# Attention block on one core: probabilities transposed by VectorE squares and on-chip transfers

**Trace summary.** The page is one execution under the profiler, slowest core; times in us unless marked ns, Lnnn a source line. Parts: engine busy times, 40 slices in busy tenths (PEclk is TensorE's granted clock), DMA queues, the critical chain, the costliest instruction groups (busy, mean ns, idle before and its releaser), DMA issues.

```text
span 3354.3 us, 50290 instructions
## 1 busy us (share of the span) xinstructions
PE 3319.7 (99%) x16960; PEld 2780.8 (83%) x16960; DVE 2155.5 (64%) x3285; ACT 1553.8 (46%) x2574; POOL 535.5 (16%) x490
## 2 busy tenths in 40 slices
PE   7999999999999999999999999999999999999999
PEld 6888888888888888888888888888888888888887
DVE  6666657666566665666656666666665657656665
ACT  4544535445444444444444444444544445445443
POOL 3111201112111121111112111120111211112111
PEclk9999999999999999999999999999999999999999
DMA  3011020100101001020010200102001020010101
GB/s 113 1 42 36 4 74 1 54 24 10 67 1 69 9 18 59 1 77 1 26 52 1 77 1 26 52 1 77 1 26 52 1 77 1 26 52 1 51 1 38
DMA packets 47280, 109.04 MB, mean 33 GB/s; under 512 B 5344, under 2 KB 5344, under 8 KB 46816
## 3 DMA queue, kind: packets, MB, share of 16 engines
q1 hardware_dynamic: 46800, 104.88, 8.9%
q10 hardware_dynamic: 144, 0.01, 0.0%
HBM read 71.32 MB, written 33.55 MB: 31 GB/s over the span
## 4 chain that ended last, share of the span: by engine, by line
PE 97%; issue 2%; DVE 1%; POOL 1%; ACT 0%; DMA 0%; DVEq 0%; POOLq 0%; ACTq 0%
PE bank L676 41%; PE attended L676 21%; PE ring L676 19%; PE ring L817 10%; PE ring L836 3%; PE bank L698 1%; PE ring L698 1%; DVE rows L604 0%; DVE vt L593 0%; POOL x_in L350 0%; POOL wo_lo L366 0%; DVE bn L503 0%; DMA vec<-vectors_dram 0%; POOL w_lo L366 0%; PE bank L703 0%
## 5 line engine op out<-in xcount | busy, mean ns | idle before, releaser
L589 DVE TENSOR_TENSOR turned_lo<-ring,turned_hi 128x512 fp32r<-128x512 f32 x1024 | 676.1, 687 | 402.5 <-ACT turned_hi L424 335.8
L424 ACT ACTIVATE turned_hi<-ring 128x512 fp32r<-128x512 f32 x1024 | 595.0, 600 | 635.2 <-PE ring L836 372.4
L357 POOL TENSOR_SCALAR probs<-probs,row_scale 128x1024 f32<-128x1024 f32 x384 | 433.6, 1129 | 2573.6 <-DVE row_scale L546 2573.5
L440 ACT ACTIVATE probs<-bank,neg_max 128x1024 f32<-128x1024 f32 x512 | 572.1, 1117 | 523.1 <-DVE neg_max L540 518.4
L540 DVE TENSOR_REDUCE neg_max<-bank 128x1 f32<-128x1024 f32 x512 | 627.3, 1225 | 77.7 <-PE bank L676 38.7
L676 PE MATMUL attended<-turned_hi,v_hi 128*128 128x512 f32 x1024 | 454.6, 444 | 0.0
L817 PEld LDWEIGHTS ring<-ident,probs 128*128 128x128 f32 x3072 | 375.1, 141 | 81.3
L817 PE MATMUL ring<-ident,probs 128*128 128x128 f32 x3072 | 439.9, 272 | 0.0
L676 PE MATMUL attended<-turned_lo,v_hi 128*128 128x512 f32 x1024 | 402.6, 393 | 0.0
L676 PE MATMUL attended<-turned_hi,v_lo 128*128 128x512 f32 x1024 | 401.8, 392 | 0.0
L676 PE MATMUL bank<-k_hi,q_hi 128*128 128x512 f32 x1024 | 398.5, 389 | 0.6 <-ACT probs L440 0.6
(11 more groups left out here) (80 smaller groups left out, 4364.6 us busy)
## 6 DMA issues: line engine op xcount, KB each, us to landing
x_in<-x_dram SPq DMA_DIRECT2D x64, 512.0 KB, 6.7
rows<-x_dram SPq DMA_DIRECT2D x128, 256.0 KB, 3.8
out_dram<-rows SPq DMA_DIRECT2D x128, 256.0 KB, 2.0
probs<-w_qkv_dram SPq DMA_DIRECT2D x4, 768.0 KB, 6.9
rows<-w_out_dram SPq DMA_DIRECT2D x1, 1024.0 KB, 8.3
vec<-vectors_dram ACTq DMA_DIRECT2D x1, 12.0 KB, 3.9
```

The source lines that it names most:

```text
L357: pool.tensor_scalar(probs[:, t, :], probs[:, t, :], row_scale[:, t:t + 1], 1.0, ALU.mult, ALU.mult).then_inc(probs_ready, 1)
L424: act.activation(pair_of(step)[0], psum(step, n), ACT.Copy).then_inc(done, 1)
L440: act.activation(probs[:, t, :], bank[:, s:s + 2, :].rearrange("p b n -> p (b n)"), ACT.Exp, bias=neg_max[:, t:t + 1], accum_out=row_sum[: ...
L589: dve.tensor_tensor(lo, psum, hi.bitcast(F32), ALU.subtract).then_inc(free, 1)
```

**Starting point.**

- time, median of 3 runs: 3356.23 us (3355.61 to 3356.31)
- span of the profiled execution: 3354.3 us
- TensorE busy: 3319.7 us, 99%
- VectorE busy: 2155.5 us, 64%
- ScalarE busy: 1553.8 us, 46%
- GpSimd busy: 535.5 us, 16%
- DMA, mean over the span: 33 GB/s

**Task.**

```python
mean = jnp.mean(x, axis=(1, 2, 3), keepdims=True)
var = jnp.var(x, axis=(1, 2, 3), keepdims=True)
y = (x - mean) / jnp.sqrt(var + EPS)
y = y * gn_weight[None, :, None, None] + gn_bias[None, :, None, None]
y = y.reshape(b, c, s).transpose(0, 2, 1)
q, k, v = jnp.split(y @ qkv_w.T + qkv_b, 3, axis=-1)
q, k, v = (heads(q), heads(k), heads(v))
attn = jax.nn.softmax(jnp.einsum('bhqd,bhkd->bhqk', q, k) * scale, axis=-1)
o = jnp.einsum('bhqk,bhkd->bhqd', attn, v)
o = o.transpose(0, 2, 1, 3).reshape(b, s, c) @ out_w.T + out_b
return x + o.transpose(0, 2, 1).reshape(b, c, h, w)
```

**Patch.** VectorE transposes each scaled tile of probabilities in squares of 32 by 32, in one instruction, into "blocks". Then 32 transfers a unit, each of 32 partitions by 4 keys' blocks by 512 bytes, carry the squares from SBUF to their partitions in "turned". ScalarE takes the high part of "turned" and GpSimd subtracts it in place, two key blocks at a time. The columns of "turned", and so of the attended product, stand in block order, and the copies out of PSUM put them in query order. GpSimd scales all four tiles. Scores run one unit ahead: while a unit is attended, the next one is scored and turned. Split weights go to HBM at the start, and SBUF holds those of two heads; each head's are loaded again for every image. All other results use the ring of three PSUM banks, and the four others hold scores alone. Shown are the new parts; the old ones are in the kernel above.

```diff
-        w_hi = sb("w_hi", [P, HEADS, 3, CC, D], F32R)
-        w_lo = sb("w_lo", [P, HEADS, 3, CC, D], F32R)
+        w_now = sb("w_now", [P, 2, 2, PIECE], F32R)
...
-        turned_hi = sb("turned_hi", [P, HI_SLOTS, HALF], F32R)
-        turned_lo = sb("turned_lo", [P, RING, HALF], F32R)
+        blocks = sb("blocks", [P, KEYS, GROUPS, P])
+        turned = sb("turned", [P, KEYS, HALF], F32R)
+        turned_hi = sb("turned_hi", [P, KEYS, HALF], F32R)
...
         @block.sync
+            def move_blocks(i, n):
+                for a in range(GROUPS):
+                    for g in range(GROUPS):
+                        sp.dma_start(
+                            turned[g * SQ:(g + 1) * SQ, i * 4:(i + 1) * 4, a * P:(a + 1) * P].bitcast(F32),
+                            blocks[a * SQ:(a + 1) * SQ, i * 4:(i + 1) * 4, g, :],
+                        ).then_inc(turned_landed[i][n % 2], DMA_DONE)
...
+            def load_weights(h, free_at):
+                sp.wait_ge(ring_ready, free_at)
+                sp.dma_start(w_now[:, h % 2, :, :].rearrange("p a n -> p (a n)").bitcast(F32),
+                             w_split[h % HEADS].rearrange("p a n -> p (a n)").bitcast(F32)
+                             ).then_inc(w_loaded[h % 2], DMA_DONE)
...
+                for n in range(1, UNITS + 1):
+                    if n == UNITS:
+                        for m in range(CC):
+                            store(m, 0)
+                    if n < UNITS or not last:
+                        sp.wait_ge(blocks_ready, TILES * UNITS * b + TILES * (n + 1))
+                        sp.sem_inc(sp_turn, 1)
+                        sp.wait_ge(attend_done, PAIRS * (UNITS * b + n - 1) + 2)
+                        move_blocks(0, n)
+                    if n == UNITS:
+                        for m in range(CC):
+                            load_rows(m, 0)
+                    if n < UNITS or not last:
+                        sp.wait_ge(attend_done, PAIRS * (UNITS * b + n))
+                        move_blocks(1, n)
+                    if n == 2:
+                        load_weights(3, place.count(("q", 1, 1)))
+                    if n in (4, 6) and not last:
+                        load_weights(n // 2 + 2, place.count(("q", n // 2, 1)))
...
         @block.gpsimd
+            def low_part(unit, i):
+                pool.wait_ge(hi_ready, PAIRS * unit + i + 1)
+                pair = slice(2 * i, 2 * i + 2)
+                pool.tensor_tensor(turned[:, pair, :], turned[:, pair, :].bitcast(F32),
+                                   turned_hi[:, pair, :].bitcast(F32), ALU.subtract).then_inc(lo_ready, 1)
...
         @block.scalar
+            def high_part(b, n, i):
+                act.wait_ge(turned_landed[i // 2][n % 2], landed_by(b, n))
+                pair = slice(2 * i, 2 * i + 2)
+                act.activation(turned_hi[:, pair, :], turned[:, pair, :].bitcast(F32), ACT.Copy).then_inc(hi_ready, 1)
...
         @block.vector
+            def turn(unit, t):
+                dve.wait_ge(probs_ready, TILES * unit + t + 1)
+                dve.transpose(
+                    blocks[:, :, :, t * SQ:(t + 1) * SQ].rearrange("p k g j -> p (k g) j"),
+                    probs[:, t, :].rearrange("p (b j) -> p b j", j=SQ),
+                ).then_inc(blocks_ready, 1)
+
+            def moved(b, n):
+                for i in range(2):
+                    dve.wait_ge(turned_landed[i][n % 2], landed_by(b, n))
...
+                for s in range(1, UNITS + 1):
+                    ahead = UNITS * b + s + 1
...
+                    if scored:
+                        maximum(ahead, 2)
+                        maximum(ahead, 3)
+                        inverse(ahead, 2)
+                        inverse(ahead, 3)
...
+                    if scored:
+                        moved(b, s)
+                        turn(ahead, 0)
+                    if results:
+                        finish(place, results.pop(0), b)
+                    if scored:
+                        turn(ahead, 1)
+                        turn(ahead, 2)
+                    if results:
+                        finish(place, results.pop(0), b)
+                    if scored:
+                        turn(ahead, 3)
+                    for result in results:
+                        finish(place, result, b)
...
         @block.tensor
-                def turn(c):
-
-                    where = ring_bank()
...
-                    for t in range(TILES):
-                        done = nc.tensor.transpose(where[:, t * P:(t + 1) * P], probs[:, t, c * P:(c + 1) * P],
-                                                   ident[:, :])
-                    done.then_inc(ring_ready, 1)
...
+            def attend(unit, i):
+                pe.wait_ge(hi_ready, PAIRS * unit + i + 1)
+                pe.wait_ge(lo_ready, PAIRS * unit + i + 1)
+                product(attended[:, :], lambda c: (v_hi[:, c, :], v_lo[:, c, :]),
+                        lambda c: (turned_hi[:, c, :], turned[:, c, :]), KEYS,
+                        2 * PASSES * i, 2 * PASSES * (i + 1)).then_inc(attend_done, 1)
...
+                for result in segment(0, last):
+                    fill(result)
+                attend_pairs(0, 0)
+                begin_scores(2)
+                for s in range(1, UNITS + 1):
+                    results = list(segment(s, last))
+                    attend_pairs(s - 1, 2)
+                    while results and results[0][0] == "tv":
+                        fill(results.pop(0))
+                    if s < UNITS - 1 or not last:
+                        scores(UNITS * b + s + 1, 2)
+                        scores(UNITS * b + s + 1, 3)
+                    for result in results:
+                        fill(result)
+                    if s < UNITS:
+                        attend_pairs(s, 0)
+                        if s < UNITS - 2 or not last:
+                            begin_scores(s + 2)
```

More of the change, by code:

```diff
@@ L42 @@
 RING = 3
-HI_SLOTS = 4
 BN = 6
+PASSES = 3
+PIECE = 3 * CC * D
+QUERY = CC * D
+SCALE = float(D) ** -0.5
+DMA_DONE = 16
+HALF_LANDED = DMA_DONE * GROUPS * GROUPS
 GAMMA, BETA, QKV_B, OUT_B = 0, CC, 2 * CC, 2 * CC + 3 * HEADS
 VECTORS = OUT_B + CC
[L51 to L64, removed]
@@ L67, in in_ring @@
[L67 to L99, removed]
@@ L102, in results @@
[L102 to L140, removed]
+NEXT = HEADS
+FIRST_RESULTS = [("mean", 0, 0), ("variance", 0, 0), ("k", 0, 0), ("k", 0, 1), ("q", 0, 0),
+                 ("vt", 0, 0), ("vt", 0, 1), ("q", 0, 1), ("tv", 0, 0), ("tv", 0, 1)]
+def segment(s, last):
+    h = s // 2
+    if last and s >= 6:
+        return {6: [("tv", 3, 0), ("tv", 3, 1)], 7: [("project", 0, m) for m in range(CC)],
+                8: [("project", 1, m) for m in range(CC)]}[s]
+    keys = [("k", h + 1, 0), ("k", h + 1, 1), ("q", h + 1, 0)]
+    turned = [("tv", h, 0), ("tv", h, 1)]
+    if s == 0:
+        return keys
+    if s == 8:
+        return turned + [("project", 1, m) for m in range(CC)]
+    if s % 2 == 0:
+        return turned + ([("variance", 0, 0)] if s == 4 and not last else []) + keys
+    mean = [("mean", 0, 0)] if s == 3 and not last else []
+    queries = [("vt", h + 1, 0), ("vt", h + 1, 1), ("q", h + 1, 1)]
+    return mean + queries + ([("project", 0, m) for m in range(CC)] if s == 7 else [])
@@ new lines, in in_order, with two_parts, __init__, count @@
+def in_order(last):
+    return [r for s in range(9) for r in segment(s, last)]
+def two_parts(result):
+    return result[0] in ("q", "k", "tv")
+START_N = len(FIRST_RESULTS)
+START_HI = sum(map(two_parts, FIRST_RESULTS))
+BATCH_N = len(in_order(False))
+BATCH_HI = sum(map(two_parts, in_order(False)))
+assert BATCH_N % RING == 0
+class Place:
+    def __init__(self, results, n_before, hi_before):
+        self.results, self.n_before, self.hi_before = results, n_before, hi_before
+    def count(self, result):
+        return self.n_before + self.results.index(result) + 1
+    def bank(self, result):
+        return (self.count_here(result) - 1) % RING
+    def count_here(self, result):
+        first = 0 if self.results is FIRST_RESULTS else START_N
+        return first + self.results.index(result) + 1
+    def hi_count(self, result):
+        return self.hi_before + sum(map(two_parts, self.results[:self.results.index(result) + 1]))
@@ L236, in attention_program @@
         pool_turn = sem("pool_turn")
[L238 to L243, removed]
+        sp_turn = sem("sp_turn")
+        staged = [blocks[:, :, :, :].rearrange("p k g n -> p (k g n)")[:, 0:PIECE],
+                  blocks[:, :, :, :].rearrange("p k g n -> p (k g n)")[:, PIECE:2 * PIECE],
+                  probs[:, :, :].rearrange("p t n -> p (t n)")[:, 0:PIECE],
+                  probs[:, :, :].rearrange("p t n -> p (t n)")[:, PIECE:2 * PIECE],
+                  rows[:, :, :].rearrange("p m n -> p (m n)")]
+        o_flat = [o[:, :, :].rearrange("p h n -> p (h n)") for o in (o_hi, o_lo)]
```

(284 more changed lines are left out.)

532 lines of the change are left out of this document (180 added, 352 removed).

**Estimate beforehand.** TensorE was taken to bound the kernel, 2918 us left without its transposes, with a 21.7 us loop just under its 22.8 us a unit; 23.6 us a unit plus 60 us of start and end gave 3080 us, range 2920 to 3500 us.

**Outcome.** Run time went up by 24.8%.

| | before | after |
|---|---|---|
| time, median of 3 runs | 3356.23 us | 4190.45 us (4186.96 to 4190.94) |
| span of the profiled execution | 3354.3 us | 4185.2 us |
| TensorE busy | 3319.7 us, 99% | 3201.9 us, 77% |
| VectorE busy | 2155.5 us | 1996.4 us |
| GpSimd busy | 535.5 us | 1875.6 us |

The ratio is 1.2483, with a 95% interval of 1.2461 to 1.2505: 834 us slower.

The account below looks back on a forecast made before the run.

Parts of the forecast that it names:

- TensorE loses 13% of the chain and 2918 us are left: Transposes of the probabilities (L817, L836), about 436 us of 3354 us, leave TensorE; 22.8 us remain for each of 128 units.
- the new work fits VectorE and GpSimd: Under 22.8 us a unit: VectorE swaps eight 687 ns subtractions for four 1.2 us transposes; GpSimd gets four 2.3 us subtractions.
- one copy of "blocks" closes a loop of transposes, 32 issues and landing: VectorE and SyncE wait for each other: 6.3 us, 11.3 us, about 3 us, other issues 1.1 us; 21.7 us a round.
- 32 issues take 11.3 us: SyncE's part of the loop: 32 transfers from "blocks" a unit, issued at 0.354 us each.
- 0.45 us as its worse case: Price of one SyncE issue; it would add 3 us to the loop, so 24.8 us or about 3170 us.
- three other issues a unit, 1.1 us: Loop term for three issues besides the 32 transfers, 1.1 us of the 21.7 us round.
- 60 us for start and end: Time added for the kernel's start and end to 23.6 us a unit, giving 3080 us.
- the 23.6 us forecast: Expected time a unit, with a little of the loop showing over TensorE's 22.8 us.
- The way named to the other side: 512-byte pieces, 256 per DMA engine a unit, at 102 ns: about 32 us a unit, 4100 us; slower overall had chance 0.34.

**Why the prediction was wrong.**

The main cause: SyncE issues 32 on-chip transfers for each of 128 units one after another, at 0.64 us each. These issues, 21.4 us, are the long part of a loop whose parts wait for one another: VectorE's four transposes into the one copy of "blocks", the issues, the landing of the last transfer, 29.3 us a unit in all. With 16 of the 32 left out the kernel took 3068.59 us instead of 4190.45 us; with all 32 sent and half the bytes in each it took 4137.72 us. Moving eight of the issues to ScalarE's queue, with all the work kept, took it to 3722.07 us.

- **That TensorE loses 13% of the chain and 2918 us are left.** Right as a sum, but TensorE was not the bound any more. With 16 of a unit's 32 transfers left out it is busy for 2922.1 us of a span of 3066.8 us. In the changed kernel it is busy for 77% of the span and holds 9% of the chain of waits.
- **That the new work fits VectorE and GpSimd.** Right: they are busy for 48% and 45% of the span. A transpose took 1228 ns (forecast 1.2 us), a subtraction on GpSimd 2375 ns (2.3 us).
- **That one copy of "blocks" closes a loop of transposes, 32 issues and landing.** Right as a mechanism. In the round read from the trace the transposes with two results between them took 6.2 us (forecast 6.3 us), landing 2.0 us (forecast about 3 us).
- **That 32 issues take 11.3 us.** This term failed. It took the 0.354 us of the row loads from HBM for the price of every issue. The on-chip transfers have 0.601 us and 0.04 us to the next, and one of 1.9 us in the round read: 21.4 us. So that round came to 29.5 us instead of 21.7 us, over TensorE's 22.8 us instead of just under it. The forecast had 0.45 us as its worse case. A loop forecast within 1.1 us of the bound, on one borrowed price, did not bear a chance of 0.64 for faster.
- **That three other issues a unit, 1.1 us, are all that shares the queue.** This failed too. At the end of an image SyncE's stores, loads and their waits, and TensorE's output projections ahead of the last products, stand between two units' transfers: 25.7 us an image, 411 us in all, where the forecast added 60 us for start and end. By trace, 128 rounds of 29.3 us and these make 4161 us of 4185 us. Of the 1110 us between forecast (3080 us) and measurement, rounds of 29.3 us instead of the 23.6 us forecast make some 730 us and the ends of the images some 350 us.
- **The way named to the other side, 4100 us by 102 ns for each 512-byte piece.** Its number came near the measured time by luck; its cause was wrong. The queue's packets took 43 ns each (41.6% of 16 spans of 4185.2 us over 646416 packets), the 512-byte pieces among them 34 ns in the mean, and half as many pieces took only 53 us off.

The reloaded weights cost 25 us (4165.04 us without the reloads). Two ways of shortening the issuing did less than their count says: sixteen transfers of double size took 4190.99 us, since all then wait for the unit before to be attended in full, and sixteen issues on ScalarE took 4123.49 us, since ScalarE's own work waits behind them (10.5 us idle in one round).

The Trainium skill, "DMA: Bandwidth & Descriptors", section "Issuing engines are not separate DMA queues", says that issuing from several engines saves only the sequencer's time, which is usually small beside the transfer. In this kernel it is not small: one issue takes 0.60 us beside the 2.0 us from its start to its landing, and while landings overlap, the issues of one queue do not, so 32 of them take 21.4 us of a round; eight moved to a second queue saved 468 us.

What stays open: why an issue costs 0.60 us here and 0.354 us for the row loads. The number of 512-byte pieces is not it (0.597, 0.601 and 0.617 us for 64, 128 and 256), nor is a queue that is still busy: the first transfer of a round, after some 7.6 us without an issue, took 0.60 us too. One dimension more in the pattern, or the on-chip target, was not tried. That all transfers at a quicker issue would reach the 3069 us of the kernel with 16 of 32 left out is not shown either.

**What to carry to other kernels.**

Where a change replaces compute by many small transfers, count the issues on each queue and price them from an issue of the same kind, not from the cheapest row at hand; then lay them into the loop that the buffers close, and ask what else that queue carries. A loop that comes out within a few per cent of the bound is a coin toss, above all with a term that no row of the trace shows. Moving issues to an engine with idle time helps only as far as its own next step is not the one that the loop waits for: eight issues moved to ScalarE gained 468 us here, sixteen only 67 us.

**What the runs showed of the hardware.**

The price of an issue hardly depends on how much it moves: 0.597 us for 32 KB in 64 pieces of 512 bytes, 0.601 us for 64 KB in 128, 0.617 us for 128 KB in 256. SyncE's and ScalarE's queues, sending side by side, took 0.602 and 0.627 us an issue. A few of the changed kernel's 4096 took far longer than the median of 0.601 us, up to 2.14 us. An issue holds up the engine whose queue it is in: ScalarE stood idle for 10.5 us over sixteen.

After the wait shown here TensorE also ran slower for a while. Windows of the kernel after, on core 0: busy time of each engine, granted clock, DMA share and GB/s; TensorE waits in the first, and the scores begin in the second.

```profile
2004.00:2010.00 6.00, 0.00 (x0) 0.00 (x0) 6.00 (x7) 2.63 (x4) 5.32 (x4) 0.76 0.57 235
2010.24:2013.80 3.56, 3.56 (x8) 2.81 (x9) 0.60 (x1) 0.00 (x0) 2.36 (x2) 0.50 0.38 90
2014.20:2028.00 13.80, 13.80 (x63) 11.41 (x62) 5.16 (x9) 7.21 (x11) 6.23 (x5) 1.00 0.40 94
```

After six idle microseconds the first 3.6 us of matmuls ran at a granted clock of 0.50, the 1.2 GHz level, then at 1.00, the 2.4 GHz level. In usual rounds this lies beside the chain of issues and adds nothing to the time; at the end of an image it does, since the 12.7 us of output projections that stand in the chain (2092.64 to 2105.36) had a mean granted clock of 0.87. The mean clock of the kernel, 0.866, is in the main a result of the waits and not their cause: with 16 of a unit's 32 transfers left out it was 0.985.
